# Layer 0's cross attention: half of the tokens by masked keys in eight groups on chip, the other half by stacked queries through DRAM

## The chip, the cores and the metric

The kernel runs on the 8 cores of one Trainium2 chip, each with its five engines: TensorE (PE; its weight loads are told apart as PEld), VectorE (DVE), ScalarE (ACT), GpSimd (POOL) and SyncE (SP), which here only issues the DMAs. The cores do not talk to each other. The metric is device microseconds of the slowest core.

## What is computed

Two transformer layers over x (2 x 1024 x 256) with a context (2 x 77 x 192). Layer 0 has cross attention and an MLP, layer 1 has self attention, cross attention and an MLP, all with 16 heads of 16:

```python
# layer 0, y is the context
xn, yn = layernorm(x, ln1_w, ln1_b), layernorm(y, ln2_w, ln2_b)
q = (xn @ Wq).reshape(B, N1, H, hd).transpose(0, 2, 1, 3)
kv = (yn @ Wkv).reshape(B, y.shape[1], 2, H, hd)            # k, v
attn = softmax(einsum('bhqd,bhkd->bhqk', q, k) * scale)
x = x + (einsum('bhqk,bhkd->bhqd', attn, v) @ Wproj + bproj)
x = x + gelu(layernorm(x, ln3_w, ln3_b) @ W1 + b1) @ W2 + b2
# layer 1
x = x + mha(ln1(x), ln1(x));  x = x + mha(ln2(x), context);  x = x + mlp(ln3(x))
```

Each core writes 256 of the 2048 rows of the result. Since layer 1's self attention needs all 1024 tokens of a batch, each core computes layer 0 for all 1024, and layer 1 for its own 256.

## The kernel before

**Tiling.** Tokens lie in two chunks of 512 (`CH`), each of four tiles of 128. `A0[c]` is the normalized and transposed chunk c of layer 0: statistics (`dve_stats`), `pool_rstd`, `dve_norm`, PE transposes (`pe_norm_transposes`), scale and bias on ACT (`act_split`: tile XF, then its rounded copy XTH) and the remainder XTL = XF - XTH on DVE (`dve_xl`). Weights are split in the same way into WH and WL by POOL (`weights(k)` in the stream of POOL). A product is three matmuls (`split_mm`, L353 to L355).

**Cross attention of layer 0, both chunks.** `pe_item` makes the queries of 128 features by 512 tokens; there are four such items here (two halves of the features by two chunks). Each is cut into three bf16 parts (`act_part1`, `dve_res`, `act_part2`, `pool_part3`), written to DRAM (`sp_store`, L1057) and read back stacked, so that one head has 112 rows of the tile STK (`sp_load_q`, L1067 and L1069). The keys go the same way (tile KSC). `pe_cross_step` then runs over units of four heads and 512 tokens: at step s it makes the maxima's scores of unit s (L466), and, three steps later (`lag`), the scores proper (L452) of unit s-3, whose exponentials are ACT's (L700), the values of the unit before (L477) and the transposes back (L509) of the one before that. The row maxima travel by themselves: DVE reduces them (L867), POOL splits them in three (`pool_msplit`), PE transposes them (L502), DVE copies them to nrow (L896) and a DMA puts them into three further rows of STK (`sp_rows`, L1082), for which the scores wait. There are 8 units, so 13 steps.

**Behind it.** At steps 8 to 12 the first chunk is projected (`P0[0]`, L322), normalized (`M0[0]`) and the layer 1 context keys and values are made (`pe_context(1)`); then `pe_transposes(P0[1])` (L322 again) and the MLP of layer 0 begin, `pe_m1` first.

**Cross attention of layer 1** works otherwise, for 256 tokens in four groups (a tile of 128 tokens by 8 heads): keys masked by head (`KM`, from KHL and hmask on POOL, L1669), scores in fp32 pairs for eight heads at once (`pe_group_scores`), maximum and subtraction on DVE (L906, L910), exponential on ACT (L713), 8 transposes into two PSUM banks, one emptied by ACT (L719) and one by DVE (L917), values (L616), a copy (L725), transposes back (L625), and division on DVE (L925, L927). Nothing of it goes through DRAM.

**Order.** Each engine's program is written out by hand and runs strictly in that order, with semaphore waits between the engines. `WARM` is four counts of idle matmuls (L335) put between the first stages on PE.

Of the kernel before, what the change touches and what calls it, by code (L numbers as in the profile page):

```python
# [12 lines left out]
P = 128  # L13
# [5 lines left out]
CH = 512  # L19
# [31 lines left out]
NWB, ROUND, MLPB = 16, 8, 8  # L51

# [18 lines left out]
def build(nc, x_d, ctx_d, w_d, wm_d, wc_d, cols_d, rows_d, out_d):  # L71
    es = ExitStack()
    with es:
# [4 lines left out]
        def scratch(name, n):  # L78
            return nc.dram_tensor(name, [HD, 3, HEADS, n], BF16, kind="Internal").ap()
        q0_parts = [scratch(f"q0_parts_{c}", CH) for c in range(NC)]  # L80
# [55 lines left out]
        KM = [w[:, WB_SK:WB_SK + 3, :].rearrange("p b n -> p (b n)")[:, 0:CT * HPM * L]  # L136
              .rearrange("p (m h n) -> p m h n", m=CT, h=HPM) for w in (WH, WL)]
# [65 lines left out]
        cx = [stage(c_yt=2, c_tr=2, c_mm=3, c_p1=2, c_r=2, c_p2=2 * (1 - n), c_p3=2 * (1 - n), c_v=1) for n in range(2)]  # L203
        cxn = stage(c_bn=1, c_bn2=1, c_var=1, c_rs=1, c_n=1)
        cst = stage(c_store=96, c_stack=48)
        A0 = [front(0, TPC, 0, 0, "l0_ln1_w", "l0_ln1_b", mi=0), front(TPC, TPC, 1, 2, "l0_ln1_w", "l0_ln1_b", mi=1)]
        P0 = [front(0, TPC, 0, 2, xa=0)]
        M0 = [front(0, TPC, 1, 2, "l0_ln3_w", "l0_ln3_b", mi=0)]
        P0.append(front(TPC, TPC, 0, 0, xa=1))
# [10 lines left out]
        for c in range(NC):  # L220
            for m in range(CT):
                ITEMS.append((A0[c], WB_Q0, m, "zero", CH, (4, 6)[c] + m, q0_parts[c]))
# [36 lines left out]
        stk = [[stage(**{f"stk{q}_{j}": 32}) for q in range(NQ)] for j in range(NC)]  # L259
        C0 = cross(0, NQ * NC, TPC, 3)  # L260
# [31 lines left out]
        GROUPS = [(t, m) for m in range(CT) for t in range(OT)]  # L292
        NG = len(GROUPS)
        q2 = stage(q_mm=CT, q_high=CT, q_low=CT)
        G2 = stage(g_smax=NG, g_max=NG, g_shift=NG, g_exp=NG, g_tr=2 * NG, g_ev0=NG, g_ev1=NG, g_pv=NG, g_os=NG,
                   g_back=NG, g_rec=NG, g_out=NG)
        km = stage(k_mask=2 * CT)
# [114 lines left out]
        def pe_context(pe, layer, bank, what):  # L412
            st = cx[layer]
            if what == "tr":
                src = CX if layer else CN
                for k, (c0, cn) in enumerate(((0, P), (P, CTX - P))):
                    nc.tensor.transpose(PS[0:cn, bank + k, 0:L], src[:, c0:c0 + cn], identf[0:L, 0:L]
                                        ).then_inc(st["c_tr"].sem, 1)
            if what == "k":
                pe.wait_ge(*st["c_yt"].at(2))  # L420
                pe.wait_ge(ld["wc"], 32)
                for m in range(CT):
                    nc.tensor.matmul(PS[:, bank + m, 0:L], WCA[:, 0, layer, m * P:(m + 1) * P], YT[:, layer, 0, :],
                                     start=True, stop=False)
                    nc.tensor.matmul(PS[:, bank + m, 0:L], WCA[0:CTX - P, 1, layer, m * P:(m + 1) * P],
                                     YT[0:CTX - P, layer, 1, :], start=False, stop=True).then_inc(st["c_mm"].sem, 1)
            if what == "v":

                pe.wait_ge(*st["c_r"].at(1))
# [5 lines left out]
        def q_stack(C, u, rows, i):  # L435

            return STK[0:rows, u // NQ, QUAD * (u % NQ) + i, :]

        def pe_cross_step(pe, C, s):
# [17 lines left out]
            def smax(g):  # L457
                q, k = s % NQ, C.groups * s + g
                if g == 0:

                    join(pe, stk[s // NQ][q], f"stk{q}_{s // NQ}")
# [113 lines left out]
        def pe_group_q(pe, m):  # L575
            pe.wait_ge(*A2["xl"].at(CT))
            pe.wait_ge(*split["w_low"].at(WB_CQ + 1))
            split_mm(PS[:, 4 + m, 0:OWN], [(wsq(WH, WB_CQ, ct, m * P, P), wsq(WL, WB_CQ, ct, m * P, P),
                                            XTH[:, A2.slot, ct, 0:OWN], XTL[:, A2.slot, ct, 0:OWN])
                                           for ct in range(CT)]).then_inc(q2["q_mm"].sem, 1)  # L580

        def pe_group_scores(pe, g):

            t, m = GROUPS[g]
            pe.wait_ge(*q2["q_low"].at(m + 1))
            pe.wait_ge(*km["k_mask"].at(2 * CT))

            pe.wait_ge(*G2["g_shift"].at(g - 1))
            cols = slice(t * P, (t + 1) * P)
            for b in range(2):  # L590
# [3 lines left out]
                                  KM[0][:, m, heads, :].rearrange("p h n -> p (h n)"),  # L594
                                  KM[1][:, m, heads, :].rearrange("p h n -> p (h n)"))])
            last.then_inc(G2["g_smax"].sem, 1)

        def pe_group_transposes(pe, g):
            pe.wait_ge(*G2["g_exp"].at(g + 1))
            for b in range(2):  # L600

                pe.wait_ge(*G2[f"g_ev{b}"].at(g))
                for j in range(QUAD):
                    last = nc.tensor.transpose(PS[0:L, 4 + b, j * P:(j + 1) * P],
                                               EX[:, g % RING, b * QUAD + j, :], identf[:])
                last.then_inc(G2["g_tr"].sem, 1)

        def pe_group_values(pe, g):
            t, m = GROUPS[g]

            pe.wait_ge(*G2["g_out"].at(g - 1))
            for i in range(HPM):
                b, j = divmod(i, QUAD)
                if j == 0:
                    pe.wait_ge(*G2[f"g_ev{b}"].at(g + 1))
                last = nc.tensor.matmul(PS[VW * j:VW * j + VW, 6 + g % 2, b * P:(b + 1) * P],  # L616
                                        VCP[:, 1, m * HPM + i, :], EXT[:, g % RING, b, j * P:(j + 1) * P],
                                        start=True, stop=True)
            last.then_inc(G2["g_pv"].sem, 1)

        def pe_group_back(pe, g):
            pe.wait_ge(*G2["g_os"].at(g + 1))
# [1121 lines left out]
```

## Time and profile before

| | |
|---|---|
| median of 3 runs | 284.23 us (282.6 to 284.26) |
| the profiled execution | 282.47 us; its slowest core, core 5, spans 280.7 us |
| the cores | 273.5 to 280.7 us |
| busy on core 5 | PE 87%, DVE 56%, ACT 49%, POOL 39% |
| chain that ended last | PE 62%, DVE 12%, DMA 10%, ACT 5%, issue 5%, POOL 3%, SP's queue 2% |
| DMA share of the chain | 3% the MLP weights of layer 1, 3% STK<-q_parts, 2% X<-x |

A time in the trace counts from the core's first instruction. A busy PE is not a PE at its peak, since matmuls are pipelined. The span of a core is shorter than the time of the execution by what lies around it (here 1.8 us).

### The profile page before, as it was taken

The numbers are of one execution on the slowest core, as the hardware profiler recorded it, in microseconds if no ns is written. First come the engines' busy times: TensorE is split into PE (matmuls) and PEld (weight loads), VectorE is DVE, ScalarE is ACT, GpSimd is POOL, SyncE is SP. The second block draws the span as 40 slices with busy tenths as digits, with TensorE's granted clock in tenths as the row PEclk, the third lists the DMA queues.
The fourth block names the chain that finished last, engine by engine and source line by source line (L and its number), as shares of the span: only waits on it lengthen the run. The fifth ranks groups of instructions, "written<-read, shape, count | busy, mean of one in ns | idle before, by whom it ended". The sixth has DMA issues, their size and how long they took to land.

```text
span 280.7 us, 4846 instructions; the slowest of 8 cores (273.5 to 280.7 us)
## 1 busy us (share of the span) xinstructions
PE 244.9 (87%) x1740; PEld 164.3 (59%) x1740; DVE 156.7 (56%) x332; ACT 138.4 (49%) x266; POOL 110.5 (39%) x180
## 2 busy tenths in 40 slices
PE   7599544998995999999997797999999888899895
PEld 5477342444563889997896252644444444766494
DVE  0484453245375475485536887477884356773532
ACT  1336302547764537446652324577878721353162
POOL 5127646644427039963011213251397843000300
PEclk9759975559998899999999997999999999999999
DMA  6983685604500000000283942434400000000001
GB/s 124 305 279 87 143 232 164 184 12 146 155 0 4 12 0 2 0 0 5 84 193 102 226 113 91 134 102 156 177 3 3 3 0 0 2 2 0 0 4 37
DMA packets 11059, 23.06 MB, mean 82 GB/s; under 512 B 2670, under 2 KB 7867, under 8 KB 10331
## 3 DMA queue, kind: packets, MB, share of 16 engines
q1 hardware_dynamic: 11035, 22.75, 29.3%
q8 instruction: 14, 0.23, 0.3%
q14 instruction: 10, 0.08, 0.1%
HBM read 18.58 MB, written 3.92 MB: 80 GB/s over the span
## 4 chain that ended last, share of the span: by engine, by line
PE 62%; DVE 12%; DMA 10%; ACT 5%; issue 5%; POOL 3%; SPq 2%; DVEq 0%; ACTq 0%; POOLq 0%
PE PS L353 7%; PE PS L354 6%; PE PS L355 6%; PE PS L561 5%; PE PS L535 4%; PE PS L452 4%; PE PS L477 3%; DMA PARTS<-weights_mlp 3%; PE PS L520 3%; PE PS L405 3%; PE PS L404 3%; PE PS L408 3%; PE PS L345 3%; DMA STK<-q_parts 3%; DMA X<-x 2%
## 5 line engine op out<-in xcount | busy, mean ns | idle before, releaser
L939 DVE TENSOR_REDUCE nmax<-PS 128x1 f32<-128x512 f32 x64 | 41.2, 685 | 14.0 <-PE PS L520 13.8
L733 ACT ACTIVATE PTG<-PS 128x512 f32<-128x512 f32 x64 | 34.8, 598 | 6.2 <-PE PS L535 5.9
L819 DVE TENSOR_TENSOR GHL<-PTG,GHL 128x512 fp32r<-128x512 f32 (+1 forms) x24 | 17.3, 719 | 25.1 <-ACT GHL L683 25.1
L353 PE MATMUL PS<-XTH,WH 128*128 128x512 f32 (+1 forms) x72 | 27.4, 380 | 3.1 <-DVE XTL L793 3.1
L983 POOL TENSOR_SCALAR var_eps<-mv 128x4 f32<-128x4 f32 (+1 forms) x8 | 2.1, 268 | 65.2 <-DVE mv L768 65.2
L354 PE MATMUL PS<-XTH,WL 128*128 128x512 f32 (+1 forms) x72 | 26.1, 363 | 0.0
L355 PE MATMUL PS<-XTL,WH 128*128 128x512 f32 (+1 forms) x72 | 26.0, 362 | 0.0
L535 PE MATMUL PS<-QS,STK 115*128 115x256 bf16 x128 | 23.8, 279 | 2.1 <-DVE nmax L939 2.1
L520 PE MATMUL PS<-STK,QS 112*128 112x512 bf16 x64 | 23.8, 393 | 1.7 <-DVE X L827 1.5
L700 ACT ACTIVATE PTG<-PS 77x512 f32<-77x512 f32 x32 | 17.3, 592 | 14.2 <-PE PS L452 14.0
L867 DVE TENSOR_REDUCE nmax<-PS 128x8 f32<-128x616 f32 x16 | 12.4, 797 | 18.3 <-PE PS L466 18.1
L561 PE MATMUL PS<-PTG,VWT 128*32 128x256 f32 x256 | 20.9, 398 | 1.6 <-ACT OS L690 1.2
L678 ACT ACTIVATE PTG<-PS,colv 128x512 f32<-128x512 f32 (+1 forms) x24 | 14.8, 618 | 13.4 <-PE PS L355 12.6
L1012 POOL TENSOR_TENSOR WL<-VWT,WH 128x512 fp32r<-128x512 f32 x15 | 20.8, 1383 | 1.3
L329 PE MATMUL PS<-KSC,identb 128*128 128x512 bf16 x84 | 20.6, 379 | 0.0
L404 PE MATMUL PS<-WH,GHL 128*128 128x256 f32 x80 | 20.5, 284 | 0.0
L405 PE MATMUL PS<-WL,GHL 128*128 128x256 f32 x80 | 20.2, 284 | 0.0
L999 POOL TENSOR_TENSOR X<-X,rowv 128x256 f32<-128x256 f32 x22 | 17.3, 811 | 4.9 <-DVE XA L775 4.9
L683 ACT CAST GHL<-PTG 128x512 fp32r<-128x512 f32 (+1 forms) x24 | 13.2, 551 | 11.4 <-PE PS L408 10.9
L535 PEld LDWEIGHTS PS<-QS,STK 115*128 115x128 bf16 x128 | 10.7, 99 | 13.6 <-ACT PTG L733 4.0
L353 PEld LDWEIGHTS PS<-XTH,WH 128*128 128x128 f32 x72 | 14.2, 197 | 6.6 <-DVE XTL L793 3.3
L335 PE MATMUL PS<-identf 128*128 128x256 bf16 x108 | 16.3, 315 | 1.5 <-POOL identf L1574 1.5
(145 smaller groups left out, 527.6 us busy)
## 6 DMA issues: line engine op xcount, KB each, us to landing
STK<-q_parts SPq DMA_DIRECT2D x8, 384.0 KB, 5.4
STK<-k_parts SPq DMA_DIRECT2D x8, 384.0 KB, 5.0
VWT<-weights SPq DMA_DIRECT2D x4, 512.0 KB, 4.0
PARTS<-weights_mlp SPq DMA_DIRECT2D x1, 2048.0 KB, 8.3
VWT<-weights SPq DMA_DIRECT2D x1, 1792.0 KB, 15.5
q_parts<-PARTS SPq DMA_DIRECT2D x12, 128.0 KB
k_parts<-PARTS SPq DMA_DIRECT2D x12, 128.0 KB
QS<-q_parts SPq DMA_DIRECT2D x4, 384.0 KB, 7.0
```

Source lines behind the costliest of these rows:

```text
L329: nc.tensor.matmul(PS[:, 6, :], identb[:], KSC[:, :, :].rearrange("p h n -> p (h n)")[:, 0:512], start=True, stop=True)
L353: nc.tensor.matmul(out, lh, rh, start=(k == 0), stop=False)
L354: nc.tensor.matmul(out, ll, rh, start=False, stop=False)
L355: last = nc.tensor.matmul(out, lh, rl, start=False, stop=(k == n - 1))
L404: nc.tensor.matmul(PS[:, 4 + t, 0:D], gh, w2(WH, h), start=(h == 0), stop=False)
L405: nc.tensor.matmul(PS[:, 4 + t, 0:D], gh, w2(WL, h), start=False, stop=False)
L520: nc.tensor.matmul(PS[:, smax_bank(m), :], QS[0:SK, c, QUAD * q + i, t * P:(t + 1) * P], STK[0:SK, c, QUAD * q + i, :], start=True, stop=T ...
L535: last = nc.tensor.matmul(PS[:, st_bank(s, e), (i % 2) * OWN:(i % 2 + 1) * OWN], STK[0:SKM, c, QUAD * q + i, kt * P:(kt + 1) * P], QS[0:SK ...
L561: last = nc.tensor.matmul(PS[VW * i:VW * i + VW, 6, 0:OWN], VWT[:, KPC * cv + kv, QUAD * qv + i, :], PT[:, (2 * (s - 1) + i // 2) % EXPS, ...
L733: nc.scalar.activation(PT[:, k % EXPS, :], PS[:, st_bank(s, e), :], ACT.Exp, scale=SCALE).then_inc(C1["exped"].sem, 1)
L939: nc.vector.tensor_reduce(nmax1[:, c, q, j:j + 1], PS[:, smax_bank(m), :], AX.X, ALU.max, negate=True).then_inc(C1["maxed"].sem, 1)
L1012: nc.gpsimd.tensor_tensor(WL[:, out, :], raw, WH[:, out, :].bitcast(F32), ALU.subtract).then_inc(st["w_low"].sem, 1)
```

## The change

The first chunk of 512 tokens is now treated as layer 1's cross attention is, in eight groups (`G0`: four tiles by two halves of the heads), and the second chunk alone goes through DRAM, in four units. The helpers of the groups take the group set as an argument. Against layer 1's groups, `G0` has one PSUM bank instead of two for the transposes (both halves emptied by ACT), one for the values and one for the way back. The masked keys of layer 0 lie in the last three blocks of WH and WL, and POOL makes them (`pool_keys`) ahead of the weights. The maxima's scores of the four units are made while the last groups drain, from step 8 of 17 on; layer 1's context keys and values are made between the groups (steps 5 to 7). `WARM` loses its count of 30 and has 4 in the place of 18.

```diff
+            G.t_bank = lambda b: 4 + layer * b
+            G.pv_bank = lambda g: 6 + g % 2 if layer else 5
+            G.back_bank = lambda g: 6 + g % 2 if layer else 6
...
-        C0 = cross(0, NQ * NC, TPC, 3)
+        C0 = cross(0, NQ, TPC, 3)
...
-            for s in range(C0.steps):
+            for s in range(CROSS0 + C0.steps):
+                if 0 <= s - 2 < G0.n:
+                    pe_group_transposes(pe, G0, s - 2, [0])
+                if s < G0.n:
...
+                    pe_group_scores(pe, G0, s)
+                if 0 <= s - 2 < G0.n:
+                    pe_group_transposes(pe, G0, s - 2, [1])
+                if 0 <= s - 3 < G0.n:
...
+                    pe_group_values(pe, G0, s - 3)
+                if 0 <= s - 4 < G0.n:
+                    if s == 4:
+                        pe.wait_ge(*it["res"].at(2))
+                    pe_group_back(pe, G0, s - 4)
...
+                if s == 3:
+                    pe_item(pe, 0)
+                    pe_item(pe, 1)
...
+                pe_cross_step(pe, C0, s - CROSS0)
...
+            context_keys()
+            context_stack()
             sp_store(sp, (0, 1))
-            context_stack()
-            queries0(0, 0)
-            queries0(0, 1)
-            sp_store(sp, (2, 3))
-            rows0(0)
...
+            queries0(0)
+            queries0(1)
+            for j in range(4):
+                sp.wait_ge(*split["w_low"].at(2 * j + 2))
...
-WARM = (36, 10, 18, 30)
+WARM = (36, 10, 4)
```

**ACT in the stage of the queries.** Before, the four items follow one another and then only exponentials come (PARTS are the parts of the queries, PTG the exponentials):

```order
L657 ACTIVATE PARTS<-PS,colv 128x512 [waits stored0,mm]
L657 ACTIVATE PARTS<-PS,colv 128x512 [waits stored1,mm]
L663 CAST PARTS<-PARTS 128x512 [waits res] x2
L643 ACTIVATE XF<-PS,colv 128x512 [waits tr,xl]
L643 ACTIVATE XF<-PS,colv 128x512 [waits tr]
L648 CAST XTH<-XF 128x512 [waits xf] x2
L657 ACTIVATE PARTS<-PS,colv 128x512 [waits stored2,mm]
```

In the change the same place, from the group step 3 on (STK here is the place of a group's transposed exponentials, OS that of its values):

```order
L759 COPY STK<-PS 77x512 [waits g_pv,g_tr]
L753 ACTIVATE PTG<-PTG 128x616 [waits g_shift]
L759 COPY STK<-PS 77x512 [waits g_pv,g_tr]
L765 COPY OS<-PS 128x256 [waits g_back,g_pv]
L759 COPY STK<-PS 77x512 [waits g_pv,g_tr]
L753 ACTIVATE PTG<-PTG 128x616 [waits g_shift]
L759 COPY STK<-PS 77x512 [waits g_pv,g_tr]
L765 COPY OS<-PS 128x256 [waits g_back,g_pv]
L692 ACTIVATE PARTS<-PS,colv 128x512 [waits stored0,mm]
L692 ACTIVATE PARTS<-PS,colv 128x512 [waits stored1,mm]
L698 CAST PARTS<-PARTS 128x512 [waits res] x2
```

ACT's part of an item now stands behind a whole group step, and both copies out of the transposes' bank are ACT's.

**PE at group steps 3 and 4 of the change** (the last rows of step 3, its two items cut to their ends, and step 4; before, no group stood here, and the items followed one another):

```order
L639 MATMUL PS<-STK,VCP 32x128 [waits g_ev1]
L639 MATMUL PS<-STK,VCP 32x128 x3
L367 MATMUL PS<-XTH,WH 128x512 [waits w_low,xl]
...
L369 MATMUL PS<-XTL,WH 128x512
L624 MATMUL PS<-identf,PTG 77x128 [waits g_ev1,g_exp]
L624 MATMUL PS<-identf,PTG 77x128 x3
L367 MATMUL PS<-WH,GHL 128x308 [waits g_shift,k_mask,q_low]
...
L639 MATMUL PS<-STK,VCP 32x128 x3
L650 MATMUL PS<-identf,OS 128x128 [waits g_out,g_os,res]
L650 MATMUL PS<-identf,OS 128x128
```

The items wait for the second chunk's XTL (xl) in the middle of the groups, and the first transposes back wait for `res`, the remainders of both items.

## Rows read from the trace of the kernel before

**Rows 1.** Spans and mean granted clock of two of the eight cores.

```profile
core 0: 279.3 us, clock 0.932
...
core 5: 280.7 us, clock 0.927
```

**Rows 2.** Chain that ended last, core 5: start us, us, what.

```profile
31.42 7.29 DMA STK<-q_parts
...
41.17 4.70 DMA STK<-nrow
...
65.13 0.38 PE PS L452
...
91.88 0.43 PE PS L353
```

**Rows 3.** Timeline, core 3, PE, first MLP matmul: start us, us, engine, line.

```profile
83.95 0.78 PE L353 MATMUL PS<-XTH,WH 128*128 128x512 f32 x1
```

**Rows 4.** The same row of core 0.

```profile
86.48 0.77 PE L353 MATMUL PS<-XTH,WH 128*128 128x512 f32 x1
```

**Rows 5.** Busy time by stretch, core 5: PE, PEld, DVE, ACT, POOL, PEclk, DMA share, GB/s.

```profile
12.00:20.00 8.00, 8.00 (x34) 6.13 (x34) 6.10 (x23) 3.14 (x6) 1.78 (x2) 0.50 0.91 329
46.00:62.00 16.00, 15.65 (x93) 6.88 (x94) 6.04 (x11) 8.33 (x16) 7.88 (x18) 0.50 0.41 118
```

**Rows 6.** Timeline, core 3, PE: first scores of units 1 and 3.

```profile
49.01 0.60 PE L452 MATMUL PS<-STK,KSC 115*77 115x512 bf16 x2
...
56.88 0.60 PE L452 MATMUL PS<-STK,KSC 115*77 115x512 bf16 x2
```

**Rows 7.** Timeline, core 5: the first chunk's front, items and parts.

```profile
16.13 1.29 DVE L793 TENSOR_TENSOR XTL<-XF,XTH 128x512 fp32r<-128x512 f32 x2
...
19.64 0.78 PE L353 MATMUL PS<-XTH,WH 128*128 128x512 f32 x1
...
22.78 0.75 DVE L800 SCALAR_TENSOR_TENSOR PARTS<-PS,colv,PARTS 128x512 f32<-128x512 f32 x1 [3.13 <-ACT PARTS L657]
...
23.42 0.69 ACT L657 ACTIVATE PARTS<-PS,colv 128x512 bf16<-128x512 f32 x1 [0.67 <-PE PS L355]
...
24.69 2.27 POOL L992 TENSOR_TENSOR PARTS<-PARTS 128x512 bf16<-128x512 f32 x2 [1.91 <-ACT PARTS L663]
```

**Rows 8.** Timeline, core 5: the four groups of layer 1's cross attention.

```profile
242.24 0.80 DVE L910 TENSOR_TENSOR PTG<-PS,nmax 128x616 f32<-128x616 f32 x1
...
243.18 0.38 PE L353 MATMUL PS<-WH,GHL 128*128 128x308 f32 x1 [0.97 <-DVE PTG L910]
...
243.97 0.31 PE L355 MATMUL PS<-WL,GHL 128*128 128x308 f32 x1
...
246.15 0.72 ACT L713 ACTIVATE PTG<-PTG 128x616 f32<-128x616 f32 x1 [0.35 <-DVE PTG L910]
...
246.77 0.56 ACT L719 COPY STK<-PS 77x512 f32<-77x512 f32 x1
...
247.35 0.64 PE L616 MATMUL PS<-STK,VCP 77*32 77x128 f32 x16
247.45 0.80 DVE L910 TENSOR_TENSOR PTG<-PS,nmax 128x616 f32<-128x616 f32 x1
247.93 0.66 PE L604 MATMUL PS<-identf,PTG 128*77 128x128 f32 x4
...
249.39 0.38 PE L625 MATMUL PS<-identf,OS 128*128 128x128 f32 x2
```

**Rows 9.** Busy time of PE on the tile QS (layer 1's context), core 5.

```profile
78.00:87.00 9.00, 2.94 (x14) 1.00 0.00 0
```

**Rows 10.** Instructions of the tile KHL: duration ns min/median/max, first and last start.

```profile
L1669 POOL TENSOR_TENSOR WH<-KHL,hmask x2: 1225/1250/1276, 222.8 to 225.1; 128x616 fp32r<-128x616 f32 x2
```

**Rows 11.** The page's DMA issues: count, KB each, median us from issue to landing.

```profile
out<-X SPq DMA_DIRECT2D x1, 256.0 KB, 2.2
```

**Rows 12.** Timeline, core 5: remainder of the MLP's first input.

```profile
86.66 2.24 DVE L793 TENSOR_TENSOR XTL<-XF,XTH 128x512 fp32r<-128x512 f32 x2 [1.83 <-ACT XTH L648]
```

More of the change, by code:

```diff
@@ L289, in build, with groups @@
                     turn1["out", r] = len(turn1)
[L292 to L297, printed above, removed]
+        class Groups(dict):
+            pass
+        def groups(layer, tiles):
+            order = [(t, m) for m in range(CT) for t in range(tiles)]
+            n = len(order)
+            G = Groups(stage(g_smax=n, g_max=n, g_shift=n, g_exp=n, g_tr=2 * n, g_ev0=n, g_ev1=n, g_pv=n, g_os=n,
+                             g_back=n, g_rec=n, g_out=n, q_mm=CT, q_high=CT, q_low=CT, k_mask=2 * CT))
+            G.layer, G.order, G.n, G.tokens = layer, order, n, tiles * P
+            G.t_bank = lambda b: 4 + layer * b
+            G.pv_bank = lambda g: 6 + g % 2 if layer else 5
+            G.back_bank = lambda g: 6 + g % 2 if layer else 6
+            return G
+        G0 = groups(0, TPC)
+        G2 = groups(1, OT)
+        CROSS0 = G0.n
         def smax_bank(m):
@@ L593, in pe_group_scores, with pe_group_transposes, pe_group_values @@
                                 [(QHI[:, m, cols], QLO[:, m, cols],
[L594 to L602, printed above, removed]
+                                  KM[G.layer][0][:, m, heads, :].rearrange("p h n -> p (h n)"),
+                                  KM[G.layer][1][:, m, heads, :].rearrange("p h n -> p (h n)"))])
+            last.then_inc(G["g_smax"].sem, 1)
+        def pe_group_transposes(pe, G, g, parts=range(2)):
+            pe.wait_ge(*G["g_exp"].at(g + 1))
+            for b in parts:
+                if G.layer:
+                    pe.wait_ge(*G[f"g_ev{b}"].at(g))
+                elif b:
+                    pe.wait_ge(*G["g_ev0"].at(g + 1))
+                else:
+                    pe.wait_ge(*G["g_ev1"].at(g))
                 for j in range(QUAD):
-                    last = nc.tensor.transpose(PS[0:L, 4 + b, j * P:(j + 1) * P],
+                    last = nc.tensor.transpose(PS[0:L, G.t_bank(b), j * P:(j + 1) * P],
                                                EX[:, g % RING, b * QUAD + j, :], identf[:])
[L606 to L611, printed above, removed]
+                last.then_inc(G["g_tr"].sem, 1)
+        def pe_group_values(pe, G, g):
+            t, m = G.order[g]
+            if G.layer:
+                pe.wait_ge(*G["g_out"].at(g - 1))
+            else:
+                pe.wait_ge(*G["g_os"].at(g))
             for i in range(HPM):
@@ L650, in act_split, with act_scaled, act_copy_high @@
                     nc.scalar.copy(XTH[:, f.slot, ct, 0:n], PS[:, f.banks + ct, 0:n]).then_inc(f["xh"].sem, 1)
+        def act_scaled(act, f):
+            for ct in range(CT):
+                act.wait_ge(*f["tr"].at(ct + 1))
+                nc.scalar.activation(XF[:, ct, :], PS[:, f.banks + ct, :], ACT.Identity,
+                                     scale=col(f.w, ct), bias=col(f.b, ct)).then_inc(f["xf"].sem, 1)
+        def act_copy_high(act, f, ct):
+            act.wait_ge(*f["xf"].at(ct + 1))
+            nc.scalar.copy(XTH[:, f.slot, ct, :], XF[:, ct, :]).then_inc(f["xh"].sem, 1)
         def act_part1(act, k):
@@ L1365, in parts @@
                     act_part2(act, k)
[L1366 to L1379 removed]
+            context_t(0, 7)
@@ L1632, in _ @@
             pool_bias(F0["mxb"], "l0_b2", TPC, TPC)
-            for k in range(13, NWB):
+            join(pool, G0, "g_smax")
+            for k in range(WB_KM0, NWB):
                 weights(k)
```

575 lines of the change are left out of this document (311 added, 264 removed).

## Prediction, made before the changed kernel ran

> **What bounds the kernel now.** I read the cores first, then the chain of waits, then the timeline of the stage that changes.
>
> The metric is the slowest core, here core 5 with a span of 280.7 us, and core 0 comes close with 279.3 [rows 1]. The chain of core 5 shows where its early time goes: it waits 7.29 us for the stacked queries, then 4.70 us for the row maxima, starts the fifth of the eight units at 65.13, and reaches the first matmul of the MLP near 91.5 to 91.9 [rows 2]. I take that matmul as a marker, M. Ahead of it lies everything that the change touches, behind it nothing but renumbered items. Core 5 needs 280.7 - 91.5 = 189.2 us behind M. On core 0, M is at 86.48 [rows 4] and the rest takes 192.8 us. On core 3, M is at 83.95 [rows 3]. So M is spread over 7.6 us, and the core with the latest M sets the time.
>
> Why core 5 is late is plain in the stretch 46 to 62: its PE is busy for 15.65 of 16 us at a granted clock of 0.50, that is 1.2 GHz, the lower of its two levels [rows 5]. PE had waited for the DMAs of rows 2 before that. Core 3 spent the same stage at the upper level, and there two units take 56.88 - 49.01 = 7.87 us, so 3.93 each [rows 6]. On core 5 the four units from 45.9 (41.17 + 4.70) to 65.13 take 19.3, so 4.8 each [rows 2].
>
> **What is removed.** Four of eight units: 4 x 3.93 = 15.7 us on core 3 [rows 6], 19.3 us on core 5 [rows 2]. Their DMA work goes too, and with it most of the wait between the first items' end near 23 [rows 7] and the first scores at 45.9 [rows 2], since PE now has groups to do there. That wait cannot vanish as a whole: the rows of maxima still travel once.
>
> **What is added: the group step.** Layer 1's groups show each operation [rows 8]. On PE, six score matmuls take 0.86 us from first start to the last's (243.18 to 243.97, plus one pitch), four transposes some 0.5 (0.66 with their modelled tail), twice per group, values 0.64, the way back 0.38: together 2.9 us. On ACT one exponential 0.72, two copies at 0.56 (both are ACT's now) and the copy of the values, about 0.4, make 2.25. On DVE the maximum and the subtraction, 0.80 each, and the division make 2.1. One PSUM bank serves both halves of the transposes, so PE, ACT, PE, ACT must alternate, with ACT's exponential between them: 0.66 + 0.56 + 0.72 + 0.56 is 2.5, within PE's 2.9. Layer 1's groups, with two banks, run at (247.45 - 242.24)/3 = 1.74 us per group [rows 8]. That is the low bound. The high one is 2.9 plus the handovers, 3.1. I take 2.9, because PE in the new order meets each of these operations in one step and its own sum is already that.
>
> **The start.** The count of idle matmuls ahead of the queries falls from 18 to 4, and XTL is ready at 17.4 (16.13 + 1.29), which moves up by about 1 us because the second chunk's statistics now stand behind it. So the queries start near 17.0 where the items started at 19.64 [rows 7]. But the first shift waits for DVE. From 12 to 20 DVE is busy for 6.1 of 8 us [rows 5], and the same work, plus two remainders of 0.75 [rows 7], now lies ahead of it, with the second norm waiting for POOL's first masked keys (two at 1.25) [rows 10] and the reciprocal root behind them. I walk this to a first subtraction at 23.3 to 24.9, and to PE's first transposes at 25.9.
>
> **The walk to the units.** Steps 2 to 7 are six PE steps, 17.4 us. Between them stand:
> - ACT's scaling of the second chunk in steps 2 and 3, which the copies must wait for: 1.5 us.
> - The items in step 3 wait for the second XTL, which stands behind a shift on DVE: 2.1 us idle, then 12 matmuls, 2.8 us (a pitch of 0.23; 19.64 to 22.54 before, partly at the lower clock).
> - Step 4: the way back waits for both remainders, which wait for the parts, which are last on ACT in that step: two at 0.69, then two at 0.75 on DVE [rows 7], some 2.8 us during which PE has nothing else. Behind the waiting PE stand steps 5 and up; behind the remainders on DVE stands shift 4.
> - Layer 1's context, 2.9 us of PE [rows 9]. It is moved, not added.
> - Step 7: shift 6 stands on DVE behind the context's remainder, which waits for ACT: 0.9 us.
>
> 25.9 + 17.4 + 1.5 + 2.1 + 2.8 + 2.8 + 2.9 + 0.9 = 56.3; step 8's transposes, values and way back make it 58.5 at the first maxima's scores. Are the queries there by then? The last part ends near 44.4 (POOL takes 1.14 each [rows 7]); a store takes about 2.2 [rows 11], the stacked load 7.3 [rows 2]: 54. This is hidden, by 4.5 us of groups. POOL does its weights behind the parts, six at 1.9 until 56, just ahead of the first splitting, and the weight loads leave the queue before the rows come.
>
> From the first maxima's scores to their rows on nrow: two reductions 1.6, splitting 1.1, and PE reaches the transpose only behind the next groups' tail, about 5.5 us in all, so 64.0. The rows' DMA took 4.70 with the stacked loads in its way [rows 2]; the shortest transfer on the page takes 2.2 [rows 11]. I take 3.0, as the queue is nearly empty then. The first scores start at 67. The Trainium skill, "DMA: Bandwidth & Descriptors" (Anatomy of one DMA), gives a fixed cost of about 2.0 us whatever the size; by it the sum would be 1 us lower, and the 4.70 of the trace would be queueing.
>
> Unit 0 takes 2.8 (ACT's four exponentials and one latency). Unit 1's start at 70 corresponds to unit 5's before, from which core 5 needed 22.5 us to M. That stretch gets shorter by about 1.3. Part of the context's 2.9 leaves it, but most of that lay beside the norm's chain, and ACT's table load now stands right ahead of the norm's scaling, which takes it back. The remainder of 2.24 [rows 12] falls towards the 1.29 of rows 7, since POOL has no weights beside it: 1.0. The context's values no longer stand on DVE behind it: 0.3. The Trainium skill, "GPSIMD Engine Reference" (the table at its head), says that GpSimd shares its SBUF interface with VectorE where that reads two SBUF inputs, and the two rows agree. So M = 70 + 22.5 - 1.3, about 91.
>
> **The sum.** On core 5 that is -0.5; on core 3, whose M was 83.95, +7; on core 0 +4.5. The new M should be nearly alike on all cores, since no core waits for a large transfer ahead of it. The slowest core is then 91 + 191.5 (between 189.2 and 192.8, the worst of eight lying near the top) = 282.5, against 280.7: +1.8. The profiled execution took 282.47, so this one 284.2; the three timed runs all lie above the profiled one, and their median stands 0.6% above it. That gives 285.5 for the median. Within 1% of 284.23 a measurement of this kernel can hardly tell from no change.
>
> **Rivals.**
> 1. *The groups run at layer 1's pace.* If ACT and PE overlap as they do there, eight groups take 8 x 1.74 = 13.9 and not 23.2, so M falls by up to 9 and the slowest core ends 4 to 7 earlier: 278 to 281, and the kernel is faster. For it: the sum of 2.9 uses modelled ends. Against it: the single bank, and PE's own 2.9 of work at full clock. It decides at about 2.4 us per group. Chance 0.21.
> 2. *PE falls to the lower clock among the groups.* It idles for 2 to 3 us twice in steps 3 and 4, and before the change such waits for DMAs, though longer, were followed by a clock of 0.50 [rows 5]. At 1.2 GHz a group step's PE work is 5 and not 2.9; three such steps cost 6: 291. Against it: PE is busy around the gaps. The Trainium skill, "TensorE: Matmul & The Clock Gate" (Part 1), says that idleness gates the clock to half. Chance 0.19.
> 3. *The queries or rows come late.* If the load takes twice as long, beside the weight loads, the 4.5 us of cover are gone and about 3 us show: 288.5. For it: rows 2 have 7.29 for a load and 4.70 for the rows. Chance 0.13.
>
> The trade as walked keeps 0.47, with its own range of 282 to 289.
>
> **How the numbers follow.** The time is the trade's, 285.5. The range takes in most of rival 1 below and rival 2's start above: 280 to 291. Faster by over 1% (under 281.4) is most of rival 1 and a little of the trade, 0.22. Slower by over 1% (above 287.1) is rivals 2 and 3 and a part of the trade, 0.38. Within 1% is the rest, 0.40.
>
> **What would show it.** M between 89 and 93 on all cores; a pitch of the groups' subtractions of about 2.9 where no item stands between; PE idle for 2 to 3 us in front of the first way back, released by PARTS on DVE; no wait for STK<-q_parts; a wait of 1 to 3 us for STK<-nrow; a clock of 1.00 from 25 on. The forecast is wrong if M falls below 88, if the groups' pitch is below 2.4, or if the stretch behind M changes its length.

## The result, and the profile after

The changed kernel takes 287.99 us (median of 5 runs, 286.61 to 289.38) against 284.23: ratio 1.0163, 95% interval 1.0118 to 1.0208. It is slower by more than 1%; a second measurement of the same kernel gave 1.014 (1.007 to 1.021). The forecast was 285.5, "within 1%" first and "slower" second; 287.99 lies inside its range of 280 to 291. The profiled execution took 286.61 where the working had 284.2. In one profile used below, that of the variant "parts first", cores 4 to 7 ran disturbed at a lower clock, so only its cores 0 to 3 are read.

The cores of that execution (span in us, mean granted clock) answer to [rows 1]:

```profile
core 3: 284.8 us, clock 0.958
core 4: 277.4 us, clock 0.970
```

All eight spans average 282.2; before they averaged 276.8. Two parts make up the difference. M, the first MLP matmul, comes on average at 89.3 (86.5 before), and the stretch behind M takes 192.9 (190.3 before). I had expected the second part to be unchanged.

The chain that ended last, of core 3 of the changed kernel (start us, us, what), answers to [rows 2]:

```profile
33.33 0.77 PE PS L367
...
64.91 2.37 DMA STK<-nrow
67.53 1.04 PE PS L466 x2
...
88.72 1.29 DVE XTL L834 x2
90.69 1.32 PE PS L336 x8
...
193.90 10.82 DMA PARTS<-weights_mlp
204.87 0.62 POOL WH L1028
```

The 7.29 us for STK<-q_parts has left the chain, the rows' DMA has shrunk from 4.70 to 2.37, and the two items of the second chunk (L367 at 33.33) stand in it. The load of layer 1's MLP weights, far behind the change, is in the chain of both kernels, but it takes 10.82 us now; on core 5 of the kernel before it took 8.35:

```profile
192.24 8.35 DMA PARTS<-weights_mlp
```

It stands in the chains of all eight cores of the changed kernel and in those of four cores before.

What PE of core 3 waited for between 15 and 96 (us in total, times, longest), the changed kernel:

```profile
PE PS L336 <- DVE XA L926: 4.2, 1, 4.2
PE PS L624 <- ACT STK L759: 2.9, 4, 1.0
PE PS L650 <- DVE PARTS L841: 2.5, 1, 2.5
PE PS L367 <- DVE XTL L834: 1.8, 1, 1.8
PE PS L466 <- DMA STK<-nrow: 0.9, 1, 0.9
```

The other cores have the same five waits within 0.2 us, so they cannot make the cores differ. Yet M lies between 85.86 and 91.67. The time from the first subtraction (I call it F; it starts at 21.4 to 24.5, as the load of the input allows) to M separates the cores: 64.0 and 63.8 on cores 4 and 5, 65.5 to 68.8 on the other six. Timelines of core 4 and core 1, first subtraction, first scores, M (start us, us, engine, line, tiles, what ended the idle time):

```profile
21.84 0.80 DVE L959 TENSOR_TENSOR PTG<-PS,nmax 128x616 f32<-128x616 f32 x1
...
62.59 0.60 PE L466 MATMUL PS<-STK,KSC 115*77 115x512 bf16 x2 [0.93 <-DMA STK<-nrow]
...
85.86 0.77 PE L367 MATMUL PS<-XTH,WH 128*128 128x512 f32 x1
```

```profile
21.38 0.80 DVE L959 TENSOR_TENSOR PTG<-PS,nmax 128x616 f32<-128x616 f32 x1
...
63.66 1.04 PE L466 MATMUL PS<-STK,KSC 115*77 115x512 bf16 x2 [0.87 <-DMA STK<-nrow]
...
90.19 0.78 PE L367 MATMUL PS<-XTH,WH 128*128 128x512 f32 x1
```

From scores to M core 4 needs 23.3 us and core 1 needs 26.5. The busy times by stretch say why (columns as in [rows 5]; the one behind POOL is the granted clock). First core 4, then core 1:

```profile
60.00:70.00 10.00, 8.14 (x67) 4.02 (x65) 4.96 (x13) 6.25 (x13) 8.83 (x20) 1.00 0.03 7
```

```profile
30.00:38.00 8.00, 7.02 (x42) 5.42 (x42) 0.89 (x2) 1.77 (x3) 0.00 (x0) 0.79 0.00 0
...
60.00:70.00 10.00, 8.22 (x65) 3.61 (x55) 5.14 (x13) 3.67 (x8) 8.33 (x20) 0.64 0.09 31
70.00:80.00 10.00, 10.00 (x65) 6.71 (x63) 4.24 (x10) 6.12 (x12) 1.26 (x1) 0.85 0.01 3
```

PE has the same work and the same short waits in both. On core 1 the clock then fell to 1.2 GHz twice for a part of the stretches shown (0.79, 0.64 and 0.85 are means): behind the 1.8 us wait for XTL, and behind the wait for the first rows. The items stretch, from their start to the first way back, takes 8.0 us at the upper clock and 9.55 where it fell (cores 0, 1, 3 and 7); the units cost 3.3 us more on cores 1, 2 and 6.

### The profile page after: what moved, and what is told of

Its sections match the earlier page's. It is cut to its first block, busy times and chain, and to the rows that moved or that the text cites. A ratio compares the mean times of both kernels' runs of the same rounds, so it can differ in the third digit from the quotient of the medians.

```text
span 284.8 us, 5035 instructions; the slowest of 8 cores (277.4 to 284.8 us)
## 1 busy us (share of the span) xinstructions
PE 246.6 (87%) x1820; PEld 171.4 (60%) x1820; DVE 160.0 (56%) x346; ACT 143.7 (50%) x278; POOL 107.6 (38%) x166
## 4 chain that ended last, share of the span: by engine, by line
PE 55%; DVE 16%; DMA 10%; ACT 7%; issue 6%; POOL 2%; SPq 2%; DVEq 0%; ACTq 0%; POOLq 0%
PE PS L367 7%; PE PS L368 6%; PE PS L369 6%; PE PS L575 5%; PE PS L549 4%; DMA PARTS<-weights_mlp 4%; PE PS L624 3%; PE PS L534 3%; DVE XTL L834 3%; PE PS L359 2%; DVE bst L806 2%; DMA QS<-q_parts 2%; DMA X<-x 2%; PE PS L419 2%; PE PS L418 2%
## 5 line engine op out<-in xcount | busy, mean ns | idle before, releaser
L367 PE MATMUL PS<-XTH,WH 128*128 128x512 f32 (+1 forms) x72 | 28.9, 402 | 3.5 <-DVE XTL L834 3.5
L368 PE MATMUL PS<-XTH,WL 128*128 128x512 f32 (+1 forms) x72 | 27.3, 379 | 0.0
L369 PE MATMUL PS<-XTL,WH 128*128 128x512 f32 (+1 forms) x72 | 27.0, 376 | 0.0
L1061 POOL TENSOR_TENSOR WL<-VWT,WH 128x512 fp32r<-128x512 f32 x15 | 20.1, 1340 | 1.3
L367 PEld LDWEIGHTS PS<-XTH,WH 128*128 128x128 f32 x72 | 14.8, 206 | 7.3 <-DVE XTL L834 5.4
L624 PE MATMUL PS<-identf,PTG 128*77 128x128 f32 x96 | 15.3, 287 | 3.6 <-ACT STK L759 2.9
L759 ACT COPY STK<-PS 77x512 f32<-77x512 f32 x20 | 11.5, 577 | 12.2 <-PE PS L624 12.1
L369 PEld LDWEIGHTS PS<-XTL,WH 128*128 128x128 f32 x72 | 14.6, 203 | 2.6
## 6 DMA issues: line engine op xcount, KB each, us to landing
PARTS<-weights_mlp SPq DMA_DIRECT2D x1, 2048.0 KB, 10.8
```

The costliest lines, as they stand in the source:

```text
L367: nc.tensor.matmul(out, lh, rh, start=(k == 0), stop=False)
L368: nc.tensor.matmul(out, ll, rh, start=False, stop=False)
L369: last = nc.tensor.matmul(out, lh, rl, start=False, stop=(k == n - 1))
L624: last = nc.tensor.transpose(PS[0:L, G.t_bank(b), j * P:(j + 1) * P], EX[:, g % RING, b * QUAD + j, :], identf[:])
```

## Experiments

Each ratio is to the kernel before on the same chip. The first line is the changed kernel itself. "F to M" and "behind M" are means over the eight cores of one profiled execution, in us. None is given for "parts first".

| kernel | ratio, 95% interval | F to M | behind M |
|---|---|---|---|
| changed | 1.016 (1.012 to 1.021) | 66.3 | 192.9 |
| changed, again | 1.014 (1.007 to 1.021) | 66.3 | 191.5 |
| weights in halves | 1.014 (1.009 to 1.019) | 68.6 | 190.5 |
| parts first | 1.013 (1.005 to 1.020) | - | - |
| XTL first | 1.010 (1.007 to 1.013) | 66.4 | 191.1 |
| rows filled | 1.010 (1.006 to 1.014) | 65.8 | 190.8 |
| all filled | 0.995 (0.989 to 1.000) | 63.9 | 188.8 |
| four edits | 0.989 (0.982 to 0.996) | 62.9 | 189.5 |
| four edits, filled | 0.973 (0.966 to 0.981) | 58.9 | 189.1 |
| the same, two banks | 0.970 (0.966 to 0.974) | 58.6 | 189.4 |
| before, weights in halves | 0.995 (0.992 to 0.998) | - | 189.6 |
| before, filled | 0.994 (0.988 to 1.000) | - | 191.0 |
| before, both | 0.995 (0.991 to 0.999) | - | 189.7 |

### Why the stretch behind M is longer

On core 3 the fifth rows' DMA (QS<-nrow) is issued at 199.50, behind the 2 MB of weights that were issued at 193.90, and both land together. PE and POOL of core 3, changed kernel:

```profile
204.63 0.39 PE L549 MATMUL PS<-QS,STK 115*128 115x256 bf16 x2 [2.11 <-DMA QS<-nrow]
```

```profile
204.87 0.62 POOL L1028 TENSOR_SCALAR WH<-PARTS 128x512 fp32r<-128x512 f32 x1 [9.21 <-DMA PARTS<-weights_mlp]
```

The weights' row of the DMA issues (count, KB each, median us to landing), core 3: of the kernel before, of the changed kernel, and of the one with halves.

```profile
PARTS<-weights_mlp SPq DMA_DIRECT2D x1, 2048.0 KB, 7.6
```

```profile
PARTS<-weights_mlp SPq DMA_DIRECT2D x1, 2048.0 KB, 10.8
```

```profile
PARTS<-weights_mlp SPq DMA_DIRECT2D x2, 1024.0 KB, 4.9
```

```diff
-            sp.dma_start(RAWM, wm_d).then_inc(ld["mlp1"], 16)
-            for r in range(NQ, NR):
+            sp.dma_start(RAWM[:, 0:4, :], wm_d[:, 0:4, :]).then_inc(ld["mlp1"], 16)
+            rows1(NQ)
+            sp.dma_start(RAWM[:, 4:8, :], wm_d[:, 4:8, :]).then_inc(ld["mlp2"], 16)
+            for r in range(NQ + 1, NR):
                 rows1(r)
```

POOL waits for the second half before its fifth block.

> The changed kernel with one edit: layer 1's MLP weights (2 MB) are loaded as two halves, the first ahead of the fifth rows' DMA (QS<-nrow), the second behind it. In the changed kernel the 2 MB landed 8.7 to 11.0 us after its issue (7.6 to 10.1 before), and on five cores PE then waited 1.5 to 2.1 us for QS<-nrow, issued behind it. Theory A (the rows are late because they queue behind the whole transfer): the wait for QS<-nrow at the fifth rows is gone on every core, the stretch from the marker M to the end falls from a mean of 192.9 to about 191, the slowest core ends 1.5 to 2 us earlier, ratio to the kernel before about 1.010. Rival B (the stretch is longer because of the granted clock and the cores' alignment): the wait goes but the stretch stays within 0.5 us of 192.9, ratio 1.015 to 1.017.

Four cores had waited, not five. The wait is gone on all eight and the stretch behind M fell to 190.5, as theory A had it. The ratio does not show it: 1.0138 has an interval that holds both theories' numbers. In the profile M came later, at 92.4 in the mean, with nothing edited ahead of it; F to M took 68.6 us.

The late load also holds PE up by a second way. POOL waits for the weights with the next maxima's parts behind them in its order, and PE waits for those parts. Core 2 of the changed kernel, PE between 185 and 215 (us in total, times, longest):

```profile
PE PS L584 <- POOL nparts L1075: 2.3, 1, 2.3
```

This wait is 0.5 to 2.3 us on all eight cores of the changed kernel and 0.2 to 0.5 on four cores of the kernel before; with the halves it is gone from every core of either. So the halves take two waits away at once, and no run parts them.

> The changed kernel again, unchanged, to see what differs from one execution to the next without an edit: on the marker M (mean over the cores 89.3 in its first profile, 92.4 in the profile of the halved weights, whose edit lies behind M) and on the stretch behind M (192.9; 191.1 in the profile of XTL first, whose edit lies ahead of it). Theory A (M and the stretch differ by 2 to 3 us through the clock and the landing of the 2 MB alone): M between 88 and 93 in the mean, stretch 191 to 193, ratio 1.012 to 1.021. Rival B (the first profile was typical to 0.5 us): M 89 to 90, stretch 192.5 to 193.3.

The unchanged kernel's second profile has M at 89.8 in the mean (86.6 to 93.1 over the cores) and 191.5 behind it, with the weights landing after 8.7 to 11.1 us and PE waiting 2.0 us for QS<-nrow on two cores. So theory A holds for the stretch, while M in the mean fits both: one profile's stretch is good to about 1.5 us, and of the 2.6 us that the first pair of profiles showed, more than half is what the first profile happened to meet. Over all four profiles of variants with the whole load and no filler at M (192.9, 191.5, 191.1, 190.8) the changed kernel's mean is 191.6; the two like it of the kernel before (190.3, 191.0) give 190.7. About 1 us is left to the change, and the load has it: from the load's issue to the core's end, in the mean over the cores, these four profiles have 90.1, 89.6, 89.3 and 88.9 us, the two of the kernel before 88.5 and 88.6, and with the halves both kernels have 88.1. From M to the issue they hardly differ (101.8 to 102.8, and 101.8 and 102.4).

> The kernel before with the same edit of the weights' load. There only one core of eight waited for QS<-nrow (1.7 us on core 7, not the slowest). Theory A (the collision belongs to the changed kernel, whose 2 MB transfer lands later): nothing to win here, ratio 0.998 to 1.001. Rival B (any shortening of that transfer helps both kernels alike, for instance through POOL, which waits for it for 6 us with the maxima's parts queued behind): ratio 0.990 to 0.995.

Theory A fell: the halves give the kernel before 0.9953 (0.9924 to 0.9982), although only one of its cores had waited for QS<-nrow. So the load costs the kernel before something too; it falls harder in the changed one. Whether the rows or POOL's parts (rival B) bring this gain isn't settled: POOL's wait for the load fell too, from 6.7 to 4.2 us on core 5. Why the same 2 MB lands after 7.5 us on one core and 11 us on another stays open. In the changed kernel's first profile core 1 issued it at 192.4 and it landed 9.0 us later, core 7 at 193.0 and it landed after 10.8; but each core's times count from its own first instruction, so the order of the cores' issues can't be read from them.

The Trainium skill, "DMA: Bandwidth & Descriptors" (Queues, rings and completion order), says that SP has one ring on each DMA engine and that descriptors are consumed in ring order; by that rule small rows issued behind 2 MB wait for it, and the trace agrees, with 204.63 and 204.87 above.

### The two waits of my walk

```diff
 # ACT, step 4: ahead of the evacuations, and not behind them
+                if s == 4:
+                    act_part1(act, 0)
+                    act_part1(act, 1)
                 if 0 <= s - 2 < G0.n:
                     act_group_evacuate(act, G0, s - 2, 0)
...
-                    parts((0, 1))
+                    act_part2(act, 0)
+                    act_part2(act, 1)
```

> The changed kernel with one edit on ACT: in step 4 the first parts of the two items are made ahead of the groups' two evacuations and not behind them, so that the remainders on DVE, and the way back on PE, need not wait for them. My working had 2.8 us of PE waiting there, the trace shows 2.53 on every core. Theory A (that wait is on the path): PE's wait for PARTS in front of the first way back falls from 2.5 to under 0.5, M comes 2 to 2.5 us earlier on every core, more on a core where the clock fell behind it (core 3, 43 to 48), slowest core -2 to -3, ratio 1.007 to 1.010. Rival B (the stacked queries or the rows come late next): the wait moves to STK<-q_parts or STK<-nrow, since the queries' parts leave only little earlier, and M moves by less than 1.

```diff
 # DVE, step 3
+                if s == 3:
+                    dve_xl(dve, A0[1])
                 if s < G0.n:
                     dve_group_shift(dve, G0, s)
-                if s == 3:
-                    dve_xl(dve, A0[1])
```

> The changed kernel with one edit on DVE: in step 3 the second chunk's XTL is made ahead of the fourth shift and not behind it. The copies that it needs are ready at 29.3 on core 3, DVE was idle from 28.6 to 30.4, and PE waited 1.81 us for it. On cores 0, 1, 3 and 7 the items behind that wait ran at the lower clock (items to way back 9.5 us there, 8.0 on the others). Theory A: PE's wait for XTL is gone, all cores keep the upper clock there, M comes 1.8 us earlier on cores 2, 4, 5, 6 and 3.3 on the others, ratio 1.007 to 1.011. Rival B (the clock falls for another reason than this gap, and comes down somewhere else in the groups): M moves by 1.8 at most on all cores and the lower clock still shows between 30 and 48 on some, ratio 1.010 to 1.014.

Both waits went. With the parts first, core 0 has its first way back without one:

```profile
31.88 0.50 PE L367 MATMUL PS<-XTH,WH 128*128 128x512 f32 x1 [1.81 <-DVE XTL L834]
37.40 0.44 PE L650 MATMUL PS<-identf,OS 128*128 128x128 f32 x2
```

Its first scores start 38.9 us behind F, where core 4 of the changed kernel needed 40.75: 1.9 earlier. But M starts 66.5 behind F, later than on core 4. Scores, M, and the clock between them on that core:

```profile
61.18 0.60 PE L466 MATMUL PS<-STK,KSC 115*77 115x512 bf16 x2 [0.95 <-DMA STK<-nrow]
...
88.76 0.78 PE L367 MATMUL PS<-XTH,WH 128*128 128x512 f32 x1
```

```profile
60.00:70.00 10.00, 8.98 (x46) 4.07 (x45) 2.82 (x8) 4.97 (x10) 7.62 (x16) 0.60 0.03 7
70.00:80.00 10.00, 9.23 (x60) 5.64 (x58) 5.51 (x16) 6.13 (x12) 1.08 (x2) 0.89 0.00 0
```

So neither theory as written: the wait for the rows is as short as before, and with the clock down the units took the 1.9 us back and 2.4 more. Cores 1 to 3 need 63.7, 64.5 and 68.0 us from F to M, where the upper clock throughout would have made it 62.1 (64.0 less 1.9). With XTL first it is the same. Core 5 kept the upper clock up to M and needs 62.0 us from F to M, exactly the 1.9 less; the other seven fell to 1.2 GHz between 60 and 80 and need 66.1 to 67.7. Rival B was right that the clock comes down elsewhere, though the ratio, 1.0098 (1.0068 to 1.0129), lies where the two theories' numbers meet.

### The clock by itself

Idle matmuls (identity by 256 columns, as WARM has them) fill PE's own waits: 14 ahead of the items, 21 ahead of the first way back, 7 and 9 around the first rows, 36 ahead of the second projection's transposes. Order and computation stay. For instance:

```diff
                     join(pe, G0, "g_ev1 g_os")
+                    pe_warm_bank(9, 5)
...
+            pe_warm_bank(36, 6)
             pe.wait_ge(*C0["t_used"].at(C0.turn["out", C0.units - 1] + 1))
```

> The changed kernel, its computation and order untouched, with idle matmuls (identity by 256 columns) put into PE's own waits: 14 ahead of the items, 21 ahead of the first way back, 7 and 9 around the first rows, 36 ahead of the second projection's transposes. The granted clock showed stretches of 3.4 us and more at the lower level behind these waits: 13 to 14 us of them between 62 and M on cores 1, 2 and 6, none on cores 4 and 5, whose M was the earliest (85.9 and 86.9 against 89.3 on average). Theory A (the gaps bring the lower clock, and the clock costs more than the gaps themselves): the clock stays at 1.00 from 20 to M on all cores, M falls to 85 to 88 on all of them, the stretch behind M loses another 0.5, slowest core -3 to -5, ratio to the kernel before 1.000 to 1.006. Rival B (the clock falls because the work itself is thin or at other places, filling does not hold it): M stays at 86 to 92, ratio 1.012 to 1.020.

Theory A held in kind (M 86.6 to 89.1, slowest core 279.8, so -5), and the gain is larger than it said: 0.995 (0.989 to 1.000) against 1.016. F to M takes 63.6 to 63.9 us on seven cores and 64.6 on one, the figure of cores 4 and 5 of the changed kernel, now for all. Core 3, filled, has the clock at 1.00 in all stretches from 24 to 80, among them

```profile
30.00:38.00 8.00, 7.83 (x75) 5.99 (x74) 2.53 (x4) 2.70 (x6) 0.00 (x0) 1.00 0.01 2
...
60.00:70.00 10.00, 9.72 (x99) 5.97 (x91) 5.37 (x14) 5.49 (x11) 8.72 (x21) 1.00 0.08 27
```

Part of the gain lies behind M: 188.8 us against the 191.6 of the unfilled profiles. The wait of 4.2 us ahead of M was followed by the lower clock on every core, and filling ended that. Five us from about M on, core 3 of the changed kernel and of the filled one:

```profile
92.00:97.00 5.00, 5.00 (x22) 4.10 (x21) 1.98 (x3) 3.11 (x6) 0.00 (x0) 0.72 0.00 0
```

```profile
86.00:91.00 5.00, 5.00 (x32) 4.51 (x33) 1.98 (x3) 3.48 (x6) 0.00 (x0) 1.00 0.00 0
```

This was not brought by the change: the kernel before waits 3.3 us there, and its clock falls too. Five us from M on, its core 3:

```profile
84.00:89.00 5.00, 5.00 (x22) 4.16 (x21) 1.96 (x3) 3.07 (x5) 0.00 (x0) 0.72 0.12 17
```

In the mean over the cores the clock of these five us is 0.75 before and 0.68 in the changed kernel, which by these numbers is worth some 0.3 us (an estimate).

> The changed kernel with idle matmuls at two of the five places alone, the two around the first rows: 7 ahead of the second transpose of maxima, 9 ahead of the first scores. With all five places filled the ratio to the kernel before was 0.995 against 1.016, M fell by 1.6 in the mean and the stretch behind it by 4. Theory A (the units are the place that costs most, since in the changed kernel the clock fell there on three cores for 10 us and in later executions on most): the lower clock between 62 and 80 is gone, the lower clock behind the items' wait stays on some cores, ratio 1.003 to 1.010. Rival B (the price lies in the groups, as my forecast's second rival had it, and at M): the clock still falls between 62 and 80, or ratio 1.012 or more.

Two of the five fillers: the lower clock between 62 and 80 is gone on all cores, it stays behind the items' wait on four, and the ratio is 1.010, the upper end of theory A's, with an interval that overlaps those of the unfilled kernel. So the units are the smaller part of the price; the three other fillers, in the groups and at M, bring 1.5% more. How that divides between the groups and M no run shows.

The Trainium skill, "TensorE: Matmul & The Clock Gate" (Part 1), says that an idle PE is gated to half its clock. The trace agrees behind the wait ahead of M, on every core; the shorter gap of 1.8 us was followed by 1.2 GHz on four cores and not on the four others, and in one profile of the kernel before (weights in halves) the wait of 3.3 us ahead of M left the clock of core 1 at 1.00.

### Both together, and what the change is worth

The four edits are the three above and ScalarE's table load one step earlier, into its idle time behind the last exponential:

```diff
+                if s == CROSS0 + 6:
+                    nc.scalar.activation(table_load[:], half[:, 0:1], ACT.Gelu)
                 if s == CROSS0 + 7:
                     act.wait_ge(*it["mm"].at(2))
                     join(act, A0[1], "xl")
-                    nc.scalar.activation(table_load[:], half[:, 0:1], ACT.Gelu)
```

> The changed kernel with four edits and no fillers: items' first parts ahead of the evacuations (2.1 us of PE's wait), XTL ahead of the fourth shift (1.9), ScalarE's table load one step earlier, ahead of its 1.4 us idle stretch in the units' end (1.4), the MLP weights of layer 1 in two halves (2.4 behind M). Theory A (waits on the path add up): M 5 us earlier, the rest 2.4 shorter, slowest core about -7, ratio 0.990 to 0.995. Rival B (each wait taken away ahead of the rows moves the lower clock to a later stretch; with one edit alone M came only 0 to 1 earlier in the mean, while 10 us at the lower clock showed behind the wait for STK<-nrow on most cores): ratio 1.002 to 1.008, with the lower clock between 58 and 80 on most cores.

0.989 (0.982 to 0.996) fits theory A's 0.990 to 0.995, and yet with rival B's clock: it falls between 50 and 80 on every core. M came 2.9 us earlier in the mean (86.4), not 5.

> The four edits and the fillers together (4 ahead of the first way back, 7 and 9 around the first rows, 24 ahead of the second projection's transposes). Theory A (waits and clock are both paid): clock 1.00 from 20 to M, M between 80 and 83 on all cores, slowest core 273 to 276, ratio 0.975 to 0.983, faster than both kernels. Rival B (fillers do nothing): like the four edits alone.

Theory A. M lies at 80.2 to 83.4, F to M between 58.7 and 59.3 on all cores, the slowest core ends at 273.9. Waits of PE, core 0, 15 to 96:

```profile
PE PS L627 <- ACT STK L762: 2.9, 4, 1.0
PE PS L526 <- DVE XA L929: 0.8, 1, 0.8
PE PS L653 <- DVE XA L979: 0.7, 1, 0.7
PE PS L336 <- DVE XA L929: 0.4, 1, 0.4
```

> The version with four edits and fillers, and with the second half of the last two groups' transposes in another PSUM bank, so that it need not wait for ACT's copy of the first half. PE waited 0.76 us there twice, in the two steps that hold no scores; in the steps with scores it ran 2.8 us without a wait. Theory A (PE's own 2.8 us per step is the pace of the groups, one bank costs only where PE has nothing else): PE's two waits of 0.76 go, M 1 to 1.5 us earlier, ratio 0.968 to 0.972. Rival B (my forecast's first rival: the one bank and its back and forth with ACT set the pace): also other steps shorten, more than 2 us; or nothing moves, since the first maxima wait for POOL next: ratio 0.972 to 0.976.

The wait for ACT's copies fell from 2.9 to 1.4 us, but F to M shrank by only 0.3, and F to the first scores by as much:

```profile
PE PS L633 <- ACT STK L768: 1.4, 2, 1.0
PE PS L519 <- issue: 0.8, 1, 0.8
...
PE PS L519 <- POOL nparts L1084: 0.5, 1, 0.5
```

The maxima's parts on POOL end what the bank had ended before (B's second half); where the view says "issue", POOL's last part ends 0.1 us before PE goes on. The ratio, 0.970, can't be told from 0.973. The edit gave the second bank to the last two groups alone, so it says nothing of the steps with scores; for those there is only the trace, in which PE never waits for ACT's copies from 39.4 to 51.4 (core 4 of the changed kernel).

> The kernel before, with idle matmuls in its two long waits: 20 ahead of the first maxima's scores (wait for STK<-q_parts), 30 ahead of the first scores (wait for STK<-nrow). It had 8 to 12 of 12 us at the lower clock between 38 and 50 on every core and up to 12 more between 50 and 62. Theory A (the lower clock behind waits costs the kernel before too): the lower clock from 38 to 62 shrinks to under 5 us on all cores, M falls from 83.9 to 91.5 down to 80 to 84, ratio 0.980 to 0.990; then the change is to be measured against this. Rival B (PE waits there for DMAs that come no earlier, so the clock costs little): ratio 0.996 to 1.002.

Neither: 0.994. The clock still fell between 36 and 45 on all cores, on core 6 again from 50 to 67: my first fillers ended 2.2 us before the DMA came (core 0).

> The kernel before with what helped the changed one where it has a place for it: the MLP weights in two halves, and idle matmuls in its waits (38 ahead of the first maxima's scores, 8 ahead of each of the next two steps, 30 ahead of the first scores). It tells what the change itself is worth once both have these. Alone the halves gave 0.995, a shorter filling 0.994. Theory A (the change pays, since PE has groups to do where the kernel before waits for DMAs): ratio 0.985 to 0.990, 1 to 1.5% above the tuned changed kernel (0.973). Rival B (all of the gain is the clock and the change is worth nothing): ratio 0.972 to 0.978.

Both theories missed: 0.995 (0.991 to 0.999). The lower clock nearly left the stretch 38 to 50 and came back between 50 and 62 on six cores, with M at 87.9 in the mean. So the changed kernel, tuned, stands at 0.970 and the kernel before, tuned, at 0.995, some 2.5% apart. That is not what the change alone is worth: the halves leave 1.014 against 0.995, and fillers alone 0.995 against 0.994, no difference. It takes the edits of order (first parts, XTL, table load) as well, of which the kernel before got none; its table load already stood earlier. That my fillers for the kernel before can be bettered isn't excluded, since they did not hold its clock.

## Why the prediction was right or wrong

**The start and the walk: each term a little long.** At the upper clock (core 4) the terms came out so:

| term | forecast | measured |
|---|---|---|
| first subtraction, all cores | 23.3 to 24.9 | 21.4 to 24.5 |
| from it to PE's first transposes | 1.0 to 2.6 | 1.66 |
| a full group step on PE | 2.9 | 2.78 |
| ACT's scaling in front | 1.5 | 1.35 |
| wait for XTL | 2.1 | 1.80 |
| wait for the remainders | 2.8 | 2.53 |
| context | 2.9 | 2.6 |
| step 7's wait | 0.9 | 0.74 |
| to the first maxima's scores | 32.6 | 30.8 |
| from there to the scores | 8.5 | 8.3 |
| scores to M | 24 | 23.3 |

The places were right; the sum from F to M was too long, 67.7 us from the early end of the forecast for F and 66.1 from the late one, against 63.9. Core 4 shows the group step: its transposes at 42.55 and 46.73 are 4.18 apart, of which the context takes 1.40, with no wait between. The second chunk's remainder ahead of M fell to 1.29 us, as forecast (88.72 in the chain of core 3).

**"The trade as walked": missed by its clock.** "A clock of 1.00 from 25 on" failed on six of eight cores. The lower clock added 1.5 to 5 us to F to M there, 3.2 in their mean. That the slowest core's M came at 91.67 against my 91 was luck: the walk was too long by about what the clock took. "Nearly alike on all cores" failed too; M is spread over 5.8 us (7.6 before). A part of that is the clock, another is the start: I had written that no core waits for a large transfer ahead of M, but F itself waits for the load of the input and differs by 3.1 us between cores. With the clock filled M still spreads over 2.5.

**Its own signs.** Two of the three signs that were to show the forecast wrong came: M fell below 88 on two cores (85.86 and 86.93), and the stretch behind M changed its length. The third did not, as the groups' pitch was 2.78.

**"The stretch behind M": missed.** I took 191.5 for the slowest core and "nothing but renumbered items". It was 193.1, and 192.9 in the mean against 190.3. This step is the 1.6 us that my profiled time was mostly short by (286.61 against 284.2, the rest M's 0.7). Measured in its place: the load of the MLP weights, 10.0 us in the mean against 8.3, and PE's two waits that hang on it, for QS<-nrow (1.5 to 2.1 us on four cores) and for POOL's parts (0.5 to 2.3 on all). Together they take 1.85 us in the mean over the cores, against 0.35 before. With the repeats the excess of the stretch is about 1 us, so more than half of this miss is what one execution happened to meet. Why the load lands later stays open. I had seen the table load "right ahead of the norm's scaling", and priced the gap that it leaves on PE at its length alone: it went from 3.3 to 4.2 us, and the clock fell behind it in both kernels.

**Rival 1 (layer 1's pace of 1.74): wrong.** The pitch was 2.78. Layer 1's 1.74 came from its first groups, when PE had no values and no way back yet; PE's own work is the pace: in the steps with scores, from step 4 on, PE waits for no copy of ACT. In the steps without scores the one bank costs 0.76 us twice, and a second bank there gained 0.3.

**Rival 2 (the lower clock among the groups): right in kind, wrong in place and size.** Behind the gaps in steps 3 and 4, up to the first scores, it cost 1.5 us on cores 0, 1 and 7 and 3.0 on core 3, not 6; in the units it cost 3.3 on cores 1, 2 and 6, where I had not looked for it. All filling together brought 2.1%. I had weighed it as one event with 0.19, when it is in all profiles of the changed kernel without fillers.

**Rival 3 (queries or rows late): wrong.** No wait for STK<-q_parts; the wait for the rows is 0.9, just under my 1 to 3, and their DMA 2.37 against my 3.0. The fixed cost of about 2.0 us that the forecast quotes stands in the Trainium skill, "DMA: Bandwidth & Descriptors" (Anatomy of one DMA), for DMAs issued by GpSimd; this one is SP's.

**The range held**, and so did the trade's own, 282 to 289; the likeliest value was 2.5 us low. The step from the profiled execution to the median was small either way: 0.6% on 284.2 would have been 285.9, not 285.5, and measured were 0.5%. M came out near by two errors that offset each other, a walk too long and a clock too high; what the time lacked was mostly the stretch behind M.

## What to carry to other kernels

Price a gap on PE twice: by its length, and by what the work behind it costs at half the clock. Taking one wait away can then gain nothing, as the clock falls behind the next one; take the waits away and fill what is left, and only then judge an edit. Give both kernels the same treatment before you say what a change is worth, and repeat a profile before you explain 2 us. And look at what a small DMA on the path is queued behind, and at what else waits for the large one, far from the edit too.

## What the runs showed of the hardware

Gaps that are equal to 0.01 us are not followed by the same clock on all cores: 1.80 us ahead of the items was followed by 1.2 GHz on cores 0, 1, 3 and 7 in one execution of the changed kernel, on 2, 3, 5, 6 and 7 in another. From F to M the cores of one execution of this kernel thus differ by 5 to 6 us. A 2 MB load, the same on all cores, landed after 7.5 to 11.1 us. Filled to one clock, the cores agree from F to M within 0.3 us, but for one that waited 0.9 us for POOL's parts of the maxima.
